# Moving the output-mixing chunks of a mixture-of-experts attention into the steps of the P.V. runs

**Trace summary.** How to read it: one execution, slowest core, us unless ns; L and a number is a source line. 1 busy time by engine, 2 the same in 40 slices (tenths; PEclk the granted TensorE clock), 3 DMA queues, 4 the chain that set the end, 5 groups by cost and what they waited for, 6 DMA issues and landing times.

```text
span 2695.4 us, 51182 instructions
## 1 busy us (share of the span) xinstructions
PE 2542.0 (94%) x17437; PEld 1688.7 (63%) x17437; DVE 2112.9 (78%) x3154; ACT 1852.9 (69%) x4430; POOL 736.6 (27%) x564
## 2 busy tenths in 40 slices
PE   5699998999999999999899999999999999999998
PEld 3557675675666756566575666656566665666665
DVE  7678776989799798878987998797787868775553
ACT  3366655867688677867776877687687768766564
POOL 1000000444145124603440452164045305410000
PEclk9799999999999999999999999999999999999999
DMA  4525353574566546556563664656466465645434
GB/s 139 147 70 137 95 151 94 156 186 121 140 162 177 131 134 187 136 135 166 142 170 105 188 173 118 165 161 189 111 174 176 126 160 148 179 124 145 115 89 102
DMA packets 753454, 385.77 MB, mean 143 GB/s; under 512 B 421616, under 2 KB 678704, under 8 KB 752816
## 3 DMA queue, kind: packets, MB, share of 16 engines
q1 hardware_dynamic: 747152, 380.66, 53.1%
q10 hardware_dynamic: 6048, 1.84, 0.3%
HBM read 274.91 MB, written 115.87 MB: 145 GB/s over the span
## 4 chain that ended last, share of the span: by engine, by line
PE 68%; DVE 17%; issue 7%; ACT 3%; DMA 2%; POOL 1%; SPq 1%; ACTq 0%; DVEq 0%; POOLq 0%
PE ps L763 14%; PE ps L785 13%; PE ps L772 13%; PE ps L832 8%; PE ps L752 7%; DVE h_ring L1285 5%; PE ps L842 4%; DVE h_nmax L1102 3%; PE ps L848 2%; DVE h_ring L1295 1%; PE ps L804 1%; SPq L550 1%; DMA v_d<-h_v_mixed 1%; DVE h_wide_a L1257 1%; POOL h_ring L699 1%
## 5 line engine op out<-in xcount | busy, mean ns | idle before, releaser
L947 ACT ACTIVATE h_prob<-ps,h_nmax 128x512 f32<-128x512 f32 x1024 | 710.2, 695 | 88.4 <-DVE h_nmax L1102 87.1
L1102 DVE TENSOR_REDUCE h_nmax<-ps 128x2 f32<-128x1024 f32 x512 | 621.5, 1214 | 117.3 <-PE ps L763 116.3
L772 PE MATMUL ps<-ident,h_prob 128*128 128x128 f32 x4096 | 620.3, 278 | 21.9 <-DVE h_probT L1347 13.7
L772 PEld LDWEIGHTS ps<-ident,h_prob 128*128 128x128 f32 x4096 | 478.4, 143 | 191.2 <-issue 109.9
L763 PE MATMUL ps<-h_qk 64*128 64x512 f32 x2048 | 583.2, 646 | 0.8 <-ACT h_prob L947 0.6
L1067 ACT ACTIVATE h_probT<-ps 128x512 f32<-128x512 f32 x796 | 478.2, 601 | 62.2 <-PE ps L772 59.4
L708 POOL TENSOR_TENSOR h_wide_c<-h_wide_c,h_ring 128x512 f32<-128x512 f32 x240 | 332.2, 1384 | 671.3 <-DVE h_ring L1295 671.3
L785 PE MATMUL ps<-h_probT,h_v_sb 128*64 128x256 f32 x4096 | 501.3, 387 | 5.5 <-DMA h_v_sb<-v_d 3.7
L785 PEld LDWEIGHTS ps<-h_probT,h_v_sb 128*64 128x64 f32 x4096 | 272.8, 137 | 311.3 <-issue 145.5
L1285 DVE TENSOR_TENSOR_SCAN h_ring<-h_ring 128x512 f32<-128x512 f32 x256 | 403.0, 1574 | 40.3 <-POOL h_ring L699 23.7
L699 POOL TENSOR_TENSOR h_ring<-h_m_xpad,h_m_b_rows 128x512 f32<-128x512 f32 x256 | 348.2, 1370 | 263.4 <-DVE h_m_xpad L1406 252.0
(11 more groups left out here) (221 smaller groups left out, 2582.1 us busy)
## 6 DMA issues: line engine op xcount, KB each, us to landing
h_mix_diag<-mix_blocks SPq DMA_DIRECT2D x128, 512.0 KB, 4.1
v_d<-h_v_mixed SPq DMA_DIRECT2D x128, 256.0 KB, 4.4
h_v_sb<-v_d SPq DMA_DIRECT2D x128, 256.0 KB, 3.2
at_d<-h_att SPq DMA_DIRECT2D x128, 256.0 KB, 3.3
h_m_b_rows<-dbl_d SPq DMA_DIRECT2D x128, 256.0 KB, 4.4
h_m_c_rows<-dbl_d SPq DMA_DIRECT2D x128, 256.0 KB, 4.5
h_mo_diag<-mo_blocks SPq DMA_DIRECT2D x120, 256.0 KB, 3.5
h_att<-at_d SPq DMA_DIRECT2D x120, 256.0 KB, 3.7
```

The source lines that it names most:

```text
L772: ins = pe.transpose(ps[:, TB + v % 2, k * P:(k + 1) * P], prob[:, v % NB, k * P:(k + 1) * P], ident[:, :])
L947: act.activation(prob[:, v % NB, :], ps[:, SB + v % 4, :], ACT.Exp, bias=nmax[:, p, j, o:o + 1], accum_out=den[:, p, j, o:o + 1]).then_inc ...
L1102: dve.tensor_reduce(nmax[:, p, j, :], ps[:, SB + 2 * w % 4:SB + 2 * w % 4 + 2, :], X, ALU.max, negate=True).then_inc(sem("row_max"), 1)
```

**Timings so far.**

| what | value |
|---|---|
| median of 3 runs | 2704.72 us (2698.43 to 2705.51) |
| the profiled execution | 2697.24 us, its span 2695.4 us |
| TensorE matmuls (PE) busy | 2542.0 us, 94% |
| VectorE (DVE) busy | 2112.9 us, 78% |
| ScalarE (ACT) busy | 1852.9 us, 69% |
| chain that ended last | PE 68%, DVE 17%, issue 7%, ACT 3% |
| mean granted TensorE clock | 0.982 of full speed |

**Task.**

```python
q = jnp.einsum('btc,hdc->bhtd', x, Wq)          # H, DH, E, K = (16, 64, 8, 2)
k = jnp.einsum('btc,hdc->bhtd', x, Wk)
...
v = jnp.einsum('bthe,bted->bhtd', mix_v, proj_v)
scores = jnp.einsum('bhid,bhjd->bhij', q * scale, k)
probs = jax.nn.softmax(scores, axis=-1)
attn = jnp.einsum('bhij,bhjd->bihd', probs, v)
gate_o = jnp.einsum('btc,hec->bthe', x, Wd)
_, sel_o = jax.lax.top_k(gate_o, K)
mask_o = jax.nn.one_hot(sel_o, E, dtype=x.dtype).sum(axis=3)
res = jnp.einsum('bthe,bthd,efd->bthf', mask_o, attn, Wo)
return res.sum(axis=2)
```

**Modification.** The chunks of `omix` move by two steps, from steps 16, 20, ..., 44 to steps 18, 22, ..., 46, which are steps with a P.V. run. The sorting within a step puts `att` first, `omix` second and all other pieces behind. The closing product `out` moves from step 47 to 49. The last job has its own list (`last`); its chunks, the row-wise closing products and their stores move by two steps as well. Loads that are placed relative to `omix` follow it.

```diff
         PIECES = {
...
-            "post": [(16 + 4 * c, "omix", c) for c in range(NCO)] + [(47, "out", 0)],
-            "last": [(16 + 4 * c, "omix", c) for c in range(NCO)]
-            + [(4 * min(2 * j + 2, NCO - 1) + 18, "out_rows", j) for j in range(J)],
+            "post": [((18, 22, 26, 30, 34, 38, 42, 46)[c], "omix", c) for c in range(NCO)] + [(49, "out", 0)],
+            "last": [(18 + 4 * c, "omix", c) for c in range(NCO)]
+            + [(4 * min(2 * j + 2, NCO - 1) + 20, "out_rows", j) for j in range(J)],
...
-        order = sorted((step_of(kind, n, u), what, c, n) for kind, n in BASE for u, what, c in PIECES[kind])
+        FIRST_IN_STEP = {"att": 0, "omix": 1}
+        order = sorted(((step_of(kind, n, u), what, c, n) for kind, n in BASE for u, what, c in PIECES[kind]),
+                       key=lambda piece: (piece[0], FIRST_IN_STEP.get(piece[1], 2), piece[1:]))
...
-                                    if u == 4 * min(2 * j + 2, NCO - 1) + 20:
+                                    if u == 4 * min(2 * j + 2, NCO - 1) + 22:
                                         wait_taken(sp, "out_rows", j, n)
```

**Predicted.** The prediction took TensorE, busy for 94% of the span, to bound the kernel. Drains saved, 11 us or perhaps 15 us, less 3 us for new waits made about 12 us fewer: 2692 us, range 2673 to 2712 us.

**After the run.** New time over old: 0.9952, so close to no change.

The changed kernel takes 2689.34 us (median of 17 runs, 2683.99 to 2699.98) against 2704.72 us before (17 runs, 2694.74 to 2713.26). The medians differ by 15.4 us. The ratio, estimated from all these runs, is 0.9952, with a 95% interval of 0.9942 to 0.9963: faster by 0.48%, or 13.0 us, with 10.0 to 15.7 us inside the interval.

What follows compares the result with a forecast made beforehand.

Steps and rivals of the forecast that it cites:

- That TensorE's packing decides: Where the change acts, TensorE is busy for 94% of the span; what counts is whether its runs pack more tightly.
- One exit per chunk, about 0.09 us, perhaps 0.12 with an earlier first mix: On TensorE, one drain on leaving the 128*64 shape goes per chunk: 11 us over 120 chunks, perhaps 15 us.
- That each chunk stood behind a score run and gave nothing away in leaving it: In ordinary jobs, a chunk stands alone between a score run and turned probabilities or a key projection; no cost was counted.
- That ScalarE's order gives back about 3 us: ScalarE must copy P.V. output and chunk before the next softmaxes; most fits its idle time, 3 us subtracted for new waits.
- The strongest way to a slower end: In steps without projections, ScalarE needs over 5 us against 4.6 us of TensorE work: 60 places losing 0.9 us, 54 us.
- The sum: Whole kernel: 11 us saved, perhaps 15 us, less 3 us for new waits, about 12 us fewer, 2692 us.

**Why the prediction was right.**

**The main cause.** TensorE bounds the kernel, and it loses time when it changes between its 128*64 shape and another. The P.V. runs and the mixing chunks both have this shape. Before, the 120 chunks of the ordinary jobs stood apart from the P.V. runs, 89 of them behind scores and all of them ahead of a 128*128 operation, so the shape was left twice. Now one exit serves both: a P.V. run takes 1.78 us to the start of the chunk instead of 1.88 us to the start of a turn (the transpose of a block of probabilities), and the chunk 1.03 us instead of 1.08 us to what follows, while the score run that lost the chunk still takes 1.06 us. That is 0.15 us per chunk, 120 x 0.15 = 18 us, or 16 us for the 109 chunks that start behind P.V. without an idle stretch. TensorE's busy time fell by 10.8 us in the two profiled executions, and by an estimate from their mean granted clocks (0.982 and 0.980) by up to 5 us more at an equal clock. The kernel gained 15.4 us by the medians (2704.72 to 2689.34 us), 10.0 to 15.7 us by the interval of the ratio.

Runs of changed kernels bear this out. With a small 128*128 filler put between the P.V. run and the chunk the kernel took 2734.41 us, 16.5 us more than the 2717.94 us with the same filler ahead of both. With a filler in the 128*64 shape between them, P.V. still took 1.78 us to what followed, and the kernel 2702.06 us, 32 us less than with the 128*128 filler there. What follows P.V. in the same shape gets its first weight load 0.21 us ahead of its first matmul; a turn gets it under 0.01 us ahead. That it is the change of shape that costs the time is shown; what inside TensorE holds the load back is not.

The Trainium skill says on its page TensorEngine Tiling (Array Packing), in Key Properties, that changing the tiling mode, and not just the tile, drains TensorE. The traces here agree in that a change of shape costs time, and add what it costs at these places: 0.10 us behind P.V.

**That TensorE's packing decides.** Right. ScalarE and VectorE have the same busy time before and after to within 0.5 us, and most of what TensorE lost in work came off the span (10.8 us less busy, 8.0 us less span).

**One exit per chunk, about 0.09 us, perhaps 0.12 with an earlier first mix.** The mechanism was right, and the size was low. The 0.09 us was read from the chunk's own end (1.07 us alone, 0.98 us before another chunk). What the change saves is the exit behind the P.V. run, which is 0.10 us, and the earlier start is worth 0.05 us. So the term is 16 to 18 us and not 11 to 15 us.

**That each chunk stood behind a score run and gave nothing away in leaving it.** The prediction described all chunks so, and its sum has no term for it. For 89 of 120 it held: scores take 1.06 us to P.V., chunk and turn alike. The other 31 chunks stood behind other pieces. A gate run (it scores the experts, in 128*128; 14 of the 31) took 1.06 us to a chunk and takes 0.87 us to a turn, so that the change saves an estimated 9 to 14 times 0.19 us there (5 of the 14 chunks started behind an idle stretch), 2 to 3 us that the prediction did not count. How much a chunk's place costs without scores ahead showed when it stood one step later, behind a turn: the turn took 0.58 us to it, and the kernel took 2717.7 us, longer than before.

**That ScalarE's order gives back about 3 us.** The amount was near by luck, for the reason was only partly right. The idle time of TensorE rose by 2.8 us net. The chunk waits for VectorE to free a PSUM bank (18.8 us), a wait that other pieces had before (11.7 + 3.1 us). Of ScalarE, TensorE's waits for probability copies rose from 7.6 to 11.0 us. ScalarE itself still waits 274.1 us for P.V. runs.

**The strongest way to a slower end.** ScalarE was to reach the next softmaxes too late by 0.9 us in 60 places. It did not happen: score runs waited 0.6 us in all for softmaxes before, and in the trace after no such wait is left.

**The sum.** The prediction had 11 to 15 us less 3 us and called it 12 us. With the terms as measured it is 16 to 18 us, and 2 to 3 us behind the gate, less about 3 us: 15 to 18 us by an estimate, at the upper end of the measured 10.0 to 15.7 us or above it. Where the remainder went was not traced. The forecast of 2692 us came close in part because the saving was put too low and the gate's term was missing, while less than the full saving reached the time.

**What to carry to other kernels.**

Where TensorE is the limit and its runs alternate between tile shapes, put runs of the same shape side by side. Which of the two came first made no difference to TensorE's work here (2.80 us for the pair either way), but it did to the waits: with the chunk first TensorE waited 31.9 us and not 20.4 us for VectorE's copy of the attention outputs, and the kernel took 2696.53 us and not 2689.34 us, though the intervals of the two ratios to before still touch. So choose the order by the waits. Price such a move from start-to-start distances of all four neighbourhoods, the two that vanish and the two that arise, and not from the durations of the runs, and count how many places really have the neighbours that one timeline shows. A run that takes the same time to whatever follows (here the scores, 1.06 us) hides most of the next run's entry: a chunk behind it loses only the 0.05 us that it gains behind P.V., and the same chunk behind another shape loses more.

**What the runs showed of the hardware.**

- Entering and leaving a shape are paid apart, and not always visibly: 0.58 us from a turn to a chunk against 0.50 us to another transpose, 0.33 us for a 16-column 128*128 filler ahead of P.V. against 0.09 us for a 128*64 one ahead of the chunk.
- At a change of shape the next run's first weight load started only with its first matmul (under 0.01 us ahead, from P.V. to turn, chunk to turn, turn to scores and scores to P.V. alike). Within a shape it ran ahead: by 0.21 us from P.V. to chunk, by 0.11 us from a turn to another transpose.
- Matmuls of the 128*64 shape ran side by side. A P.V. run alternates between two halves of the PSUM partitions, and its 16 records of 256 columns take 1.78 us in all to the chunk; the chunk, in one half alone, takes 0.058 us per record of 64 columns, by which 16 records of 256 columns one after the other would take an estimated 3.7 us (3.5 us by a turn's 0.109 us per record of 128 columns). Runs of the shape also mesh where they meet: with the chunk first, the first P.V. matmul started at 1347.15 us, ahead of the chunk's last record at 1347.20 us. The same section of the Trainium skill's page TensorEngine Tiling (Array Packing) says that different tiles can execute in parallel; the rows agree.
- The time did not follow added TensorE work in full: 120 fillers of 0.33 us each ahead of P.V. (40 us) lengthened the kernel by 28.6 us. In the traces TensorE's busy time rose by 34.6 us and its idle time fell by 4.6 us; where the rest went was not traced.
